# Macaron block: the last tile's query, feed-forward and output work in another order, with other PSUM banks

## What was changed

Up to tile 14 the order is that of before, save its end. For tile 15 the three programs are written out. On TensorE the queries 0 to 5 come first, then ffn2(14,0), queries 6 and 7, ffn2(14,1) and ffn2(14,2), the four `o_block`s, ffn2(14,3), and the four `ffn2` of tile 15. Before, ffn2(14,3) stood ahead of the `o_block`s. ScalarE and VectorE get an order to match, and banks and waits are assigned anew. No operation on data is added or left out. The diff, cut:

```diff
-    OPAIR = [PP[3], PP[2], PP[1], PP[3]]
+    def opair(k, q):
+        return PP[(3, 2, 0, 2)[q] if k == NT - 1 else (3, 2, 1, 3)[q]]

     def qbank(k, c):
-        return HB[(0, 1, 6, 7)[c % 4] if k == 0 else (1, 4, 6, 2, 4, 7, 1, 6)[c]]
+        if k == 0:
+            return HB[(0, 1, 6, 7)[c % 4]]
+        if k == NT - 1:
+            return HB[(3, 4, 2, 6, 4, 6, 5, 3)[c]]
+        return HB[(1, 4, 6, 2, 4, 7, 1, 6)[c]]
...
     def fpair(k, q):
-        return PP[(0, 1, 1, 0)[q] if k + 1 < NT else q]
+        if k == NT - 2:
+            return PP[(0, 3, 0, 1)[q]]
+        if k == NT - 1:
+            return PP[(3, 1, 0, 1)[q]]
+        return PP[(0, 1, 1, 0)[q]]
...
# TensorE
-        for k in range(1, NT):
+        for k in range(1, NT - 1):
             q_chunk(k, 0)
...
-        for q in range(4):
-            ffn2(NT - 1, q)
+        t.wait_ge(v_bo, NB - 5)
+        q_chunk(NT - 1, 0)
...
+        q_chunk(NT - 1, 5)
+        t.wait_ge(v_bf, NB - 8)
+        ffn2(NT - 2, 0)
+        t.wait_ge(v_bo, NB - 6)
+        q_chunk(NT - 1, 6)
+        t.wait_ge(a_q, 8 * NT - 7)
+        q_chunk(NT - 1, 7)
+        t.wait_ge(a_q, 8 * NT - 2)
+        t.wait_ge(v_bo, NB - 4)
+        ffn2(NT - 2, 1)
+        t.wait_ge(v_bf, NB - 7)
+        ffn2(NT - 2, 2)
+        t.wait_ge(v_bf, NB - 6)
+        o_block(NT - 1, 0)
+        t.wait_ge(a_q, 8 * NT - 1)
+        o_block(NT - 1, 1)
+        t.wait_ge(v_bf, NB - 5)
+        o_block(NT - 1, 2)
+        t.wait_ge(v_bo, NB - 2)
+        o_block(NT - 1, 3)
+        t.wait_ge(a_q, 8 * NT)
+        ffn2(NT - 2, 3)
+        t.wait_ge(v_bo, NB - 3)
+        ffn2(NT - 1, 0)
+        t.wait_ge(v_bf, NB - 4)
+        ffn2(NT - 1, 1)
+        t.wait_ge(v_bo, NB - 1)
+        ffn2(NT - 1, 2)
+        t.wait_ge(v_bf, NB - 2)
+        ffn2(NT - 1, 3)
...
# ScalarE, from the last query on
+        den_inv(NT - 1, 7)
+        tanh2(NT - 2, 0)
+        gelu(NT - 1, 0)
+        tanh2(NT - 2, 1)
+        u3_turn(NB - 5)
+        gelu(NT - 1, 1)
+        gelu(NT - 1, 2)
+        u3_turn(NB - 4)
+        tanh2(NT - 2, 2)
+        gelu(NT - 1, 3)
+        u3_turn(NB - 3)
+        u3_turn(NB - 2)
+        tanh2(NT - 2, 3)
+        u3_turn(NB - 1)
...
# VectorE, from the last o_block of tile 14 on
+        bias_o(NT - 2, 3)
+        resid2(NT - 2, 1)
+        resid3(NB - 11)
+        stats3(NB - 7)
+        q_feature(NT - 1, 0)
+        resid2(NT - 2, 2)
+        q_feature(NT - 1, 1)
+        q_feature(NT - 1, 2)
+        resid3(NB - 10)
+        attend(NT - 1, 0)
+        resid3(NB - 9)
+        q_feature(NT - 1, 3)
+        stats3(NB - 6)
+        attend(NT - 1, 1)
+        resid2(NT - 2, 3)
+        q_feature(NT - 1, 4)
+        attend(NT - 1, 2)
+        q_feature(NT - 1, 5)
+        attend(NT - 1, 3)
+        stats3(NB - 5)
+        bias_f(NT - 2, 0)
+        q_feature(NT - 1, 6)
+        bias_f(NT - 2, 1)
+        q_feature(NT - 1, 7)
+        attend(NT - 1, 4)
+        attend(NT - 1, 5)
+        attend(NT - 1, 6)
+        attend(NT - 1, 7)
+        bias_f(NT - 2, 2)
+        bias_o(NT - 1, 0)
+        resid3(NB - 8)
+        resid2(NT - 1, 0)
+        bias_o(NT - 1, 1)
+        stats3(NB - 4)
+        resid2(NT - 1, 1)
+        bias_o(NT - 1, 2)
+        stats3(NB - 3)
+        resid2(NT - 1, 2)
+        bias_o(NT - 1, 3)
+        stats3(NB - 2)
+        resid2(NT - 1, 3)
+        bias_f(NT - 2, 3)
+        stats3(NB - 1)
+        resid3(NB - 7)
+        bias_f(NT - 1, 0)
...
```

More of the change, by code:

```diff
@@ L435, in q_chunk @@
                     t.wait_ge(s_u2ld[k % 2], 16 * ((k + 1) // 2))
-            if k >= 1:
+            if 1 <= k < NT - 1:
                 if c == 0:
@@ L453, in q_chunk @@
                     t.wait_ge(a_q, 8 * k + 3)
-            elif c < 4:
+            elif k == 0 and c < 4:
                 t.wait_ge(v_b1, NB)
-            else:
+            elif k == 0:
                 t.wait_ge(a_q, c - 3)
@@ L467, in o_block @@
         def o_block(k, q):
-            if q == 0:
+            if k == NT - 1:
+                pass
+            elif q == 0:
                 if k == 0:
@@ L487, in o_block @@
                         t.wait_ge(v_V, 8 * k + c + 1)
-                    ins = t.matmul(out=OPAIR[q][:, 512 * h: 512 * h + 512],
+                    ins = t.matmul(out=opair(k, q)[:, 512 * h: 512 * h + 512],
                                    lhsT=attended(k)[:, TILE * c + 128 * q: TILE * c + 128 * q + 128],
@@ L495, in ffn2 @@
             b = 4 * k + q
-            if q == 0:
+            if k >= NT - 2:
+                pass
+            elif q == 0:
                 if k >= 1:
                     t.wait_ge(v_bf, 4 * k)
[L499 to L502, removed]
+                t.wait_ge(a_q, 8 * (k + 1) + 1)
             elif q == 1:
@@ L559, in tensor_program @@
             o_block(k, 3)
-        for q in range(4):
-            ffn2(NT - 1, q)
+        t.wait_ge(v_bo, NB - 5)
+        q_chunk(NT - 1, 0)
+        t.wait_ge(v_bo, NB - 6)
+        q_chunk(NT - 1, 1)
+        t.wait_ge(v_bo, NB - 5)
+        q_chunk(NT - 1, 2)
+        t.wait_ge(v_bo, NB - 4)
+        q_chunk(NT - 1, 3)
+        t.wait_ge(a_q, 8 * NT - 6)
+        q_chunk(NT - 1, 4)
+        t.wait_ge(a_q, 8 * NT - 4)
+        q_chunk(NT - 1, 5)
+        t.wait_ge(v_bf, NB - 8)
+        ffn2(NT - 2, 0)
+        t.wait_ge(v_bo, NB - 6)
+        q_chunk(NT - 1, 6)
+        t.wait_ge(a_q, 8 * NT - 7)
+        q_chunk(NT - 1, 7)
+        t.wait_ge(a_q, 8 * NT - 2)
+        t.wait_ge(v_bo, NB - 4)
+        ffn2(NT - 2, 1)
[19 more added lines that the diff above has]
+        ffn2(NT - 1, 3)
     def scalar_program(a):
@@ L744, in scalar_program @@
             den_ln(k, 1)
-            if k >= 1:
-                u3_turn(4 * (k - 1) + 1)
+            u3_turn(4 * (k - 1) + 1)
             den_inv(k, 1)
@@ L750, in scalar_program @@
             den_ln(k, 2)
-            if k >= 1:
-                u3_turn(4 * (k - 1) + 2)
+            u3_turn(4 * (k - 1) + 2)
             den_ln(k, 3)
@@ L757, in scalar_program @@
             den_inv(k, 3)
-            if k >= 1:
-                u3_turn(4 * (k - 1) + 3)
+            u3_turn(4 * (k - 1) + 3)
             q_out(k, 6)
@@ L768, in scalar_program, with tanh_last @@
             den_inv(k, 7)
[L769 to L778, removed]
-                gelu(k, 3)
[L780 to L794, removed]
+            tanh2(k - 1, 0)
+            gelu(k, 0)
+            tanh2(k - 1, 1)
+            tanh2(k - 1, 2)
+            tanh2(k - 1, 3)
+            gelu(k, 1)
+            gelu(k, 2)
+            u3_turn(4 * k)
+            if k < NT - 2:
+                gelu(k, 3)
+        def tanh_last(h):
             a.wait_ge(v_bf, NB + h)
@@ L797, in scalar_program @@
                          func=AF.Tanh).then_inc(a_th2, 1)
+        gelu(NT - 2, 3)
+        q_out(NT - 1, 0)
+        q_out(NT - 1, 1)
+        q_out(NT - 1, 2)
+        den_ln(NT - 1, 0)
+        q_out(NT - 1, 3)
+        den_inv(NT - 1, 0)
+        den_ln(NT - 1, 1)
+        den_ln(NT - 1, 2)
+        den_inv(NT - 1, 1)
+        q_out(NT - 1, 4)
+        den_inv(NT - 1, 2)
+        den_ln(NT - 1, 3)
+        u3_turn(NB - 7)
+        q_out(NT - 1, 5)
+        den_ln(NT - 1, 4)
+        den_inv(NT - 1, 3)
+        u3_turn(NB - 6)
+        q_out(NT - 1, 6)
+        den_ln(NT - 1, 5)
+        q_out(NT - 1, 7)
+        den_inv(NT - 1, 4)
+        den_ln(NT - 1, 6)
+        den_inv(NT - 1, 5)
+        den_inv(NT - 1, 6)
+        den_ln(NT - 1, 7)
+        den_inv(NT - 1, 7)
[12 more added lines that the diff above has]
+        u3_turn(NB - 1)
+        tanh2(NT - 1, 0)
+        tanh2(NT - 1, 1)
+        tanh2(NT - 1, 2)
+        tanh_last(0)
+        tanh_last(1)
     def vector_program(v):
@@ L948, in bias_o @@
             v.wait_ge(p_o, b + 1)
-            v.tensor_tensor(out=Tr[b % 4], in0=OPAIR[q], in1=BO, op=ALU.add).then_inc(v_bo, 1)
+            v.tensor_tensor(out=Tr[b % 4], in0=opair(k, q), in1=BO, op=ALU.add).then_inc(v_bo, 1)
         def resid2(k, q):
@@ L1062, in vector_program @@
                 bias_f(k - 1, 3)
-            if k + 1 == NT:
-                break
             bias_o(k, 0)
@@ L1071, in vector_program @@
             bias_o(k, 2)
+            if k == NT - 2:
+                break
             bias_o(k, 3)
@@ L1075, in vector_program, with bias_last, resid_last @@
             stats3(4 * k + 1)
[L1076 to L1098, removed]
+        def bias_last(h):
             v.wait_ge(p_last, h + 1)
-            if h == 0:
-                v.wait_ge(v_out, NB - 4)
-            v.tensor_tensor(out=Tf[3][:, 512 * h: 512 * h + 512], in0=fpair(last, 3)[:, 512 * h: 512 * h + 512],
+            v.wait_ge(v_out, NB - 4)
+            v.tensor_tensor(out=Tf[3][:, 512 * h: 512 * h + 512], in0=fpair(NT - 1, 3)[:, 512 * h: 512 * h + 512],
                             in1=BF[:, 512 * h: 512 * h + 512], op=ALU.add).then_inc(v_bf, 1)
-            if h == 0:
-                resid3(NB - 2)
-        for h in range(2):
```

(14 more changed lines are left out.)

## The program it belongs to

```python
# x: 32 x 2048 x 1024 float32
x = x + 0.5 * ffn(layernorm(x))
x = x + attn(layernorm(x))
x = x + 0.5 * ffn(layernorm(x))

def ffn(x):
    return tanh(x @ weight @ aux_weight1 @ aux_weight2 + bias)

def attn(x):
    Q, K, value = elu(x@Wq + bq) + 1, elu(x@Wk + bk) + 1, x@Wv + bv
    KV, Ksum = sum(K * value, axis=1), sum(K, axis=1)
    V = Q * KV / (Q * Ksum + 1e-6)
    return gelu(V @ Wo + bo)
```

## Where the time went without the edit

| | |
|---|---|
| median of 3 runs | 1476.41 us |
| the profiled execution's own time | 1469.62 us |
| its span (slowest core, core 1) | 1468.1 us |
| spans of the 8 cores | 1457.0 to 1468.1 us |
| TensorE matmul busy | 1400.5 us (95%) |
| VectorE busy | 1157.0 us (79%) |
| ScalarE busy | 816.0 us (56%) |
| GpSimd busy | 373.0 us (25%) |
| TensorE's share of the chain that ended last | 88% |

### Profiler output for the unedited kernel

The page is one execution under the profiler, slowest core; times in us unless marked ns, Lnnn a source line. Parts: engine busy times, 40 slices in busy tenths (PEclk is TensorE's granted clock), DMA queues, the critical chain, the costliest instruction groups (busy, mean ns, idle before and its releaser), DMA issues.

```text
span 1468.1 us, 22446 instructions; the slowest of 8 cores (1457.0 to 1468.1 us)
## 1 busy us (share of the span) xinstructions
PE 1400.5 (95%) x6448; PEld 627.9 (43%) x6448; DVE 1157.0 (79%) x2016; ACT 816.0 (56%) x1144; POOL 373.0 (25%) x446
## 2 busy tenths in 40 slices
PE   6965999999999999999999799999999999999996
PEld 2422444444444444444444344444444444444442
DVE  0555888888888888888746588888888888888888
ACT  0242444454544444444564676767677767676772
POOL 5101122222221122212000233322333333223333
PEclk9987999999999999999999999999999999999999
DMA  9797777998866676664361425445534455465324
GB/s 131 194 233 140 194 188 183 193 203 210 186 173 194 194 190 157 177 168 134 80 229 48 126 72 158 152 158 172 169 124 124 152 157 151 159 171 172 122 88 144
DMA packets 234713, 233.78 MB, mean 159 GB/s; under 512 B 200288, under 2 KB 204384, under 8 KB 226528
## 3 DMA queue, kind: packets, MB, share of 16 engines
q1 hardware_dynamic: 28032, 168.88, 32.4%
q10 hardware_dynamic: 196416, 48.78, 20.5%
q0 software_dynamic: 10144, 14.68, 7.1%
HBM read 114.34 MB, written 83.89 MB: 135 GB/s over the span
## 4 chain that ended last, share of the span: by engine, by line
PE 88%; DMA 3%; DVE 2%; ACT 2%; issue 2%; POOL 1%; ACTq 1%; DVEq 0%; POOLq 0%
PE pp L344 42%; PE pp L512 15%; PE pp L367 14%; PE pp L488 14%; DMA uf<-u 2%; PE pp L327 2%; PE pp L315 1%; DMA W<-A 1%; ACTq L612 1%; POOL W L227 1%; DVE xr L956 0%; ACT rr L623 0%; DVE tr L949 0%; DVE er L862 0%; ACT er L665 0%
## 5 line engine op out<-in xcount | busy, mean ns | idle before, releaser
L344 PE MATMUL pp<-u2f,W 128*128 128x512 bf16 x3008 | 669.3, 380 | 19.7 <-DMA u2f<-u 19.7
L344 PEld LDWEIGHTS pp<-u2f,W 128*128 128x128 bf16 x3008 | 294.7, 98 | 376.2 <-issue 22.6
L512 PE MATMUL pp<-Mb,uf 128*128 128x512 bf16 x1024 | 231.7, 382 | 17.1 <-DMA uf<-u 14.6
L367 PE MATMUL pp<-Mb,uf 128*128 128x512 bf16 x1024 | 232.8, 381 | 11.8 <-DMA uf<-u 11.8
L488 PE MATMUL pp<-W 128*128 128x512 bf16 x960 | 209.7, 379 | 0.0
L512 PEld LDWEIGHTS pp<-Mb,uf 128*128 128x128 bf16 x1024 | 98.4, 98 | 147.2 <-issue 35.9
L367 PEld LDWEIGHTS pp<-Mb,uf 128*128 128x128 bf16 x1024 | 100.4, 98 | 133.2 <-issue 14.5
L287 POOL TENSOR_SCALAR rs<-mv 128x1 f32<-128x1 f32 x64 | 28.5, 446 | 469.4 <-DVE mv L811 467.1
L684 ACT ACTIVATE tr<-tr 128x1024 f32<-128x1024 f32 x64 | 67.7, 1058 | 141.0 <-DVE tr L949 132.3
L249 POOL TENSOR_TENSOR rs<-rs,c_mhalf 128x1 f32<-128x1 f32 x64 | 66.2, 1034 | 313.4 <-DVE rs L825 313.4
L622 ACT ACTIVATE er<-pp,bk_s 128x512 f32<-128x512 f32 x128 | 86.8, 678 | 100.1 <-PE pp L344 59.5
(11 more groups left out here) (63 smaller groups left out, 1521.3 us busy)
## 6 DMA issues: line engine op xcount, KB each, us to landing
xr<-x SPq DMA_DIRECT2D x16, 2048.0 KB, 12.3
y1sp<-xr SPq DMA_DIRECT2D x16, 2048.0 KB, 7.1
xr<-y1sp SPq DMA_DIRECT2D x16, 2048.0 KB, 9.9
out<-xr SPq DMA_DIRECT2D x63, 512.0 KB, 2.8
u2sp<-u2f SPq DMA_DIRECT2D x16, 1024.0 KB, 4.6
u2f<-u2sp SPq DMA_DIRECT2D x15, 1024.0 KB, 11.9
W<-A POOLq DMA_DIRECT2D x16, 128.0 KB, 11.0
W<-Wt POOLq DMA_DIRECT2D x16, 128.0 KB, 13.5
```

What stands on the lines that cost most here:

```text
L344: ins = t.matmul(out=bank, lhsT=w[:, D * d + 128 * c: D * d + 128 * c + 128], rhs=fm[:, TILE * d: TILE * d + TILE], start=(d == 0), stop=( ...
L367: ins = t.matmul(out=F1PAIR(b)[:, 512 * h: 512 * h + 512], lhsT=UF[b % 4][:, 128 * c: 128 * c + 128], rhs=Mb[:, D * c + 512 * h: D * c + 5 ...
L512: ins = t.matmul(out=fpair(k, q)[:, 512 * h: 512 * h + 512], lhsT=UF[b % 4][:, 128 * c: 128 * c + 128], rhs=Mb[:, D * c + 512 * h: D * c + ...
```

## A guess before measuring

TensorE and VectorE were taken to share the limit. A sooner o_block(15,0) gave 1.9 us, gaps and slow block about 4, less 1.4 for VectorE's backlog: 4.5 us saved, so 1472.0 us, range 1467.5 to 1476.0.

## Measured

About level: a run takes 0.25% less time than it did.

The changed kernel takes 1468.52 us, the median of 23 runs, where the kernel before, over its own 23 runs, takes 1473.49 us. The ratio is 0.9975, with a 95% interval of 0.9964 to 0.9985, which is 3.7 us less (0.0025 x 1473.49), between 2.2 and 5.3. Three runs before and four after were in a slow state in which they took 1571 to 1754 us; the medians hold them, the ratio does not. The predicted 1472.0 us lay 3.5 us above the measured time, and the direction was right. The profiled execution took 1468.52 us and the span of its slowest core, core 5, was 1467.0 us.

The account below looks back on a forecast made before the run.

Parts of the forecast that it names:

- the cause it named: At the end of TensorE's work, ffn2(14,3) moved behind the last o_block covers tile 15's layer norm; gaps close or shrink.
- the middle term: Before the last ffn2 blocks, the gaps and the slow block give back about 4 us.
- together about 8 us are lost there: Before TensorE's last ffn2 blocks, gaps of 6.27 us and a slow block's 1.8 us lose about 8 us.
- The held-back ffn2(14,3) fills the gaps: Behind the last o_block, ffn2(14,3) closes the first two gaps, shrinks the third to about 1 us; about 4 us back.
- the last statistics to be delayed by 1.2 us: On VectorE behind o_block(15,0), bias_f(14,3) now delays the last statistics by 1.2 us.
- VectorE is full ahead of the last attend: VectorE hardly pauses before its last attend, so o_block(15,0) ends only 1.9 us sooner, not 3.45.
- VectorE's backlog: At the very end, VectorE's backlog of bias and residual work takes about 1.4 us back.
- The way to the other side: ffn2(14,2)'s bank wait and attends stall TensorE 5 us more, clock falls: about 1479 us; slower by over 0.2%, chance 0.10.

## Looking back

### Why the prediction was right in its number, and where its reason was wrong

The forecast was 4.5 us less, as 1472.0 us, and the kernel became 3.7 us faster by the ratio of the runs (0.9975) and 3.3 us by the last stretch, from the first query of tile 15 to the end of the span (69.7 to 66.4 us, and between 2.8 and 3.7 us core by core). The number held; the cause it named carries the smaller part. In the prediction's own terms the sum was 1.9 + 4 - 1.4 = 4.5 us, and the last stretch measures 1.1 + 3.3 - 1.1 = 3.3 us. That the middle term came near is luck: the mechanism it was worked out from gives nothing of it by itself.

**The main cause is the order of VectorE and ScalarE in the last tile, not the moved feed-forward block.** With only these two orders put into the kernel before, and ffn2(14,3) left where it stood, the last stretch took 66.5 us: the whole gain. It is not the clock's doing, since TensorE's clock still fell to 0.50 ahead of its last matmul in each of the 8 cores there, as it did before; in the whole change it fell in none. With only ffn2(14,3) moved the stretch took 68.1 us, a gain of 1.6. The two parts add up: together, with the queries' order and banks of before, they gave 64.8 us, a gain of 4.9. The rest of the change gives 1.6 of that back.

Step by step:

- *TensorE stands still 6.27 us before the last blocks and one block runs slow; together about 8 us are lost there.* Right. The gaps went from 6.3 to 1.3 us in the median core, and the block that took 5.24 us instead of 3.45 is gone.
- *The held-back ffn2(14,3) fills the gaps, which gives back about 4 us.* This is the step that failed. From the end of the last `o_block` to TensorE's end the change won 3.3 us (22.2 to 18.9): 5.0 us of gaps and the slow block's 1.8 us went, and the moved block's 3.45 us came in. But the moved block did not bring this about. With it moved alone that piece took 22.1 us, as before, and TensorE still waited 2.94 and 0.95 us (core 0), because the last statistics came only 0.9 us sooner (51.4 to 50.5 us into the stretch). With the two orders alone it took 19.0 us. The prediction took VectorE's order there as given and counted on the last statistics to be delayed by 1.2 us; in the changed kernel they end 3.2 us sooner (48.2). In the kernel before, VectorE does the statistics of a block ahead of the next block's `bias_o`; then gelu of that next block starts late and VectorE stands and waits for it (1.25 us), and each statistics stands right behind the residual that it reads. Before, core 1, the residual of block 1 and the last statistics:

  ```profile
  1438.02 1.52 DVE L956 TENSOR_TENSOR xr<-xr,tr 128x1024 f32<-128x1024 f32 x1 [1.25 <-ACT tr L684]
  1449.55 0.21 DVE L811 BATCH_NORM_AGGREGATE mv<-bst 128x2 f32<-128x12 f32 x1
  ```

  The changed order lets gelu run beside the statistics. From the first `bias_o` of tile 15 to the end of its last statistics VectorE took 19.6 us in the kernel before and 16.6 us with the two orders changed.
- *VectorE's order needs ScalarE's.* The prediction didn't see this at all. With VectorE's order alone the gain was 0.4 us, because gelu of block 2 stood on ScalarE behind the issue of a transposing DMA that waited for GpSimd, and VectorE waited 2.88 us for gelu. With the gelus of blocks 2 and 3 ahead of the transposing DMAs as well, the statistics of the last block ended at 48.5 us instead of 51.4, and the stretch was 66.5 us.
- *VectorE is full ahead of the last attend, so `o_block(15,0)` ends only 1.9 us sooner, not 3.45.* Right in kind. With the block moved alone the end of the `o_block`s came 1.8 us sooner, with the whole change 1.1. In both, the eighth matmul of `o_block(15,0)` waits for the last attended chunk on VectorE. That chunk ends 27.7 us into the stretch with the queries' order and banks of before and 28.3 us with the changed ones, which is the difference. TensorE's other waits ahead of the `o_block`s in the changed kernel, 0.74 us for a query bank and 1.07 us for bias_f(14,0), lie ahead of this one and do not set that end by themselves.
- *VectorE's backlog takes 1.4 us back at the very end.* Measured 1.1 in all, of another make: VectorE ended 2.9 us behind TensorE before and 3.2 after, which is 0.3, and the span ended 2.5 us behind VectorE before and 3.4 after, which is 0.8 of writing the output.
- *The way to the other side: ffn2(14,2) waits for bias_f(14,0) on the shared bank pair, TensorE stalls by 5 us more, and the clock falls.* The wait came, 1.07 us, and with the waits for a query bank (0.74) and for the last attended chunk (0.49) TensorE stood still for 2.3 us there; the clock stayed at 1.00.

What the whole change lacks against the 64.8 us: its `o_block`s end 0.6 us later, behind the later attended chunk, and the writing at the end takes 0.9 us more. The latter goes with the new order of the last four VectorE operations, where both half-block residuals stand together at the very end: the two kernels with that order have 3.4 us from VectorE's end to the span's, the six with the old order 2.5 to 2.6 (medians of the cores). No run changed that order by itself, so this is read from the traces and not shown; nor was it tried what of the query stage (its order or its banks) makes VectorE 0.6 us late.

The gains of the parts are shown by the last stretch, in one execution of each kernel. By whole times alone no part could be told from nothing but the moved block with both orders (0.9974, interval 0.9954 to 0.9994).

The Trainium skill, in "Perfetto Trace Analysis" under "Optimization Strategies", says that when the matmul engine is idle waiting for others, the engines that block the critical path are the ones to optimize. This case agrees: 3.2 us came from the order of two other engines, with TensorE's order untouched.

### What to carry to other kernels

Where TensorE waits at the end of a kernel, follow the chain back through all the engines before moving TensorE's work: here the last blocks' statistics on VectorE set the end, and a gelu behind a waiting DMA on ScalarE set the statistics. An engine that runs in order must not be given a wait for a slow partner ahead of work whose input is ready; when the order of one engine is changed, look at what its partners have queued ahead of the answer. And where a change is smaller than the scatter of the whole time, measure the stretch it touches on every core: that told 0.4 us here, where the whole times of ten runs could not tell 3.

### What the runs showed of the hardware

A short gap can cost more than itself. Behind a gap of 2.85 us in the kernel before, TensorE's clock stood at 0.50 (1.2 GHz), and at 1.00 (2.4 GHz) on both sides of that; the 16 matmuls there took 5.24 us where 16 take 3.45. Core 1:

```profile
1453.00:1453.80 0.80, 0.00 (x0) 0.00 (x0) 0.80 (x2) 0.00 (x0) 0.64 (x1) 1.00 1.11 398
1453.90:1457.20 3.30, 3.25 (x8) 1.16 (x9) 2.24 (x2) 0.60 (x1) 1.18 (x1) 0.50 0.78 266
1457.30:1459.00 1.70, 1.70 (x9) 0.77 (x8) 1.17 (x1) 1.30 (x2) 0.00 (x0) 1.00 1.06 316
```

With only the orders of VectorE and ScalarE changed the same came behind a gap of 3.40 us, core 4:

```profile
1448.55:1451.90 3.35, 3.35 (x9) 1.17 (x9) 2.65 (x5) 0.00 (x0) 2.71 (x4) 0.50 0.41 78
```

It is not the gap alone: in the kernel before a gap of 2.01 us on core 2 was followed by 16 matmuls in 5.30 us, and one of 1.96 us on core 1 by 16 in 3.61. What decides between the two is not shown by these runs. In the changed kernel, whose gaps there are 1.1 us at most on core 5, the clock stays at 1.00 up to the last matmul. The Trainium skill, in "TensorE: Matmul & The Clock Gate" under "Part 1: The HAM clock gate", gives the clock gate two settings only, 1.2 and 2.4 GHz. This case agrees: the windows inside such a stretch give 0.50 and those beside it 1.00.
